# A four-layer message-passing kernel: layer ends in four column blocks over 128 partitions, six search buffers, four table store buffers

**Profile.** The page is one execution under the profiler, slowest core; times in us unless marked ns, Lnnn a source line. Parts: engine busy times, 40 slices in busy tenths (PEclk is TensorE's granted clock), DMA queues, the critical chain, the costliest instruction groups (busy, mean ns, idle before and its releaser), DMA issues. The chain is left out here.

```text
span 18193.1 us, 144547 instructions
## 1 busy us (share of the span) xinstructions
PE 6557.6 (36%) x33457; PEld 4939.4 (27%) x33457; DVE 12991.2 (71%) x18130; ACT 3214.3 (18%) x4566; POOL 12649.4 (70%) x13055
## 2 busy tenths in 40 slices
PE   0111111110345444444330000000006999989994
PEld 0000000000233333333320000000005777777773
DVE  4777777774699999998773333333327999999995
ACT  0000000000122222222001111111112222222221
POOL 3777777776677777777107777777776777777775
PEclk9999999997677777777555555555558999999997
DMA  4333333332111111110332222222212222222221
GB/s 111 97 97 94 98 96 98 98 99 52 25 28 27 28 28 27 28 27 22 123 119 58 58 59 59 58 59 58 59 42 49 52 54 51 54 51 54 52 53 29
DMA packets 815996, 1106.88 MB, mean 61 GB/s; under 512 B 441714, under 2 KB 577704, under 8 KB 802673
## 3 DMA queue, kind: packets, MB, share of 16 engines
q0 software_dynamic: 437600, 503.25, 12.8%
q1 hardware_dynamic: 302643, 403.03, 8.1%
q10 hardware_dynamic: 75474, 197.60, 2.9%
HBM read 714.37 MB, written 389.45 MB: 61 GB/s over the span
## 5 line engine op out<-in xcount | busy, mean ns | idle before, releaser
L1739 POOL DMA_INDIRECT s_arena<-d_t,s_arena x6250 | 5902.5, 944 | 2086.9 <-issue 2019.5
L1717 POOL DMA_INDIRECT s_arena<-d_t,s_arena x3125 | 3040.2, 973 | 1187.3 <-issue 915.1
L1694 POOL DMA_INDIRECT d_pay<-s_arena x3125 | 3026.9, 969 | 992.4 <-issue 933.9
L1455 PE MATMUL psall<-s_arena 128*128 128x500 bf16 x1875 | 873.4, 494 | 4188.3 <-DVE s_arena L540 3793.8
L1555 PE MATMUL psall<-s_w2r,s_arena 128*128 128x384 f32 x4750 | 1773.3, 507 | 5.4 <-DVE s_arena L973 4.5
L906 DVE TENSOR_TENSOR s_arena<-s_arena,psall 128x2400 f32<-128x2400 f32 x125 | 332.0, 2656 | 1733.8 <-DMA s_arena<-d_t,s_arena 1733.8
L1390 ACT ACTIVATE s_arena<-s_arena 128x800 f32<-128x800 f32 x250 | 428.6, 1714 | 6219.1 <-DVE s_arena L1103 6219.1
L1455 PEld LDWEIGHTS psall<-s_arena 128*128 128x128 bf16 x1875 | 199.1, 106 | 4759.1 <-DVE s_arena L540 4207.4
L1555 PEld LDWEIGHTS psall<-s_w2r,s_arena 128*128 128x128 f32 x4750 | 1431.6, 317 | 36.0 <-DVE s_arena L973 5.3
L1639 PE MATMUL psall<-s_tails,s_mfix 128*128 128x32 f32 x6 | 1.9, 412 | 3971.5 <-DVE s_tails L1111 3971.5
L982 DVE TENSOR_REDUCE s_arena<-s_arena 128x64 f32<-128x1024 f32 x1000 | 1399.5, 1410 | 0.0
(11 more groups left out here) (279 smaller groups left out, 17044.1 us busy)
## 6 DMA issues: line engine op xcount, KB each, us to landing
s_arena<-d_t,s_arena POOLq DMA_INDIRECT x9375, 2.5
d_scan<-s_arena ACTq DMA_DIRECT2D x375, 400.0 KB, 2.6
s_arena<-d_ew SPq DMA_DIRECT2D x126, 800.0 KB
s_arena<-d_pay SPq DMA_DIRECT2D x33, 1650.0 KB, 7.3
d_inj<-s_agg SPq DMA_DIRECT2D x125, 400.0 KB, 3.9
s_arena<-d_inj SPq DMA_DIRECT2D x125, 400.0 KB, 3.5
d_pay<-s_arena POOLq DMA_INDIRECT x3125, 2.2
d_pay<-s_agg SPq DMA_DIRECT2D x100, 429.0 KB, 3.0
```

The costliest lines, as they stand in the source:

```text
L1455: e.matmul(R5s[:, 0:4], lhsT, rhs[:, 0:4], start=start, stop=True, skip_group_check=True)
L1694: e.indirect_dma_start(pay_d, bass.IndirectOffsetOnAxis(ap=S1.adr[s4][:, t:t + 1], axis=0), S1.pay[s4][:, 33 * t:33 * t + 33], None).then_ ...
L1717: e.indirect_dma_start(L3.gb[s][:, t], None, T3_d, bass.IndirectOffsetOnAxis(ap=L3.idx[s][:, t:t + 1], axis=0)).then_inc(sem(f"g3_{s}"), 16)
L1739: e.indirect_dma_start(L.gb[s][:, t * L.CW:(t + 1) * L.CW], None, L.tab, bass.IndirectOffsetOnAxis(ap=L.idx[s][:, t:t + 1], axis=0)).then_ ...
```

**Old kernel.**

| | us |
|---|---|
| median of 3 runs | 18205.36 (18199.86 to 18211.12) |
| profiled execution, its own time | 18194.81 |
| its span | 18193.1 |
| VectorE busy | 12991.2 (71%) |
| GpSimd busy | 12649.4 (70%) |
| TensorE matmul busy | 6557.6 (36%) |
| ScalarE busy | 3214.3 (18%) |
| mean granted TensorE clock | 0.784 |

**Reference program.**

```python
x = _layernorm(x + _L0_gnn_ref(x, edge_index, edge_weight1, edge_attr_3, edge_attr_5, L0_gnn_W))
x = _layernorm(x + _L1_gnn_ref(x, edge_attr_2, L1_gnn_weight, edge_index))
x = _layernorm(x + _L2_gnn_ref(x, edge_index, edge_attr_2, L2_gnn_g, L2_gnn_mu, L2_gnn_sigma, L2_gnn_root, L2_gnn_bias))
x = _layernorm(x + _L3_gnn_ref(x, edge_weight, edge_attr_3, edge_index, L3_gnn_w1, L3_gnn_b1, L3_gnn_w2, L3_gnn_b2))

def _layernorm(x, axis=-1, eps=1e-05):
    m = jnp.mean(x, axis=axis, keepdims=True)
    v = jnp.var(x, axis=axis, keepdims=True)
    return (x - m) / jnp.sqrt(v + eps)

# every layer, with its own message:
...
out = jax.ops.segment_sum(msg, dst, num_segments=N)
```

**Modification.**

- The gathers and scatters of the layer ends and the loads of the search are issued over all 128 partitions instead of 125. Their indices in the three spare partitions are set beyond the bound (in the search to block 0), and the node array's spare partitions are cleared at the start, ahead of its load.
- The normalisation at a layer's end runs in four blocks of 24, 24, 24 and 28 columns. A block waits for its own gathers alone (in layer 1 for all), and its square root, stores and scatters follow by block.
- The search has six loads on the way instead of three, on six semaphores, and counts with one VectorE instruction, which compares and sums, instead of two.
- The node tables have four store buffers instead of two, and TensorE's transpose and ScalarE's copy of the next group come ahead of the matmuls of this one.

```diff
--- before.py
+++ after.py
...
@@ -207,7 +210,7 @@
         for layer in (0, 2):
             cv = Carve(16000 if layer == 0 else 0)
             S = 512 if layer == 0 else 384
-            tb[layer] = (cv(128), [cv(S) for _ in range(2)], [cv(NP) for _ in range(2)])
+            tb[layer] = (cv(128), [cv(S) for _ in range(4)], [cv(NP) for _ in range(2)])
 
 
         cv = Carve()
@@ -408,6 +411,7 @@
             e.scalar_tensor_tensor(out=lo_, in0=pos, scalar=100.0, in1=v, op0=ALU.mult, op1=ALU.add).then_inc(dv.up(), 1)
 
         def vector_setup(e):
+            e.memset(xs[96:P, :], 0.0).then_inc(dv.up(), 1)
             e.wait_ge(sem("ld_dst"), 16)
             e.tensor_copy(dstf, dsti).then_inc(dv.up(), 1)
             e.memset(mask[:, 0:1], 0.0).then_inc(dv.up(), 1)
@@ -460,16 +464,20 @@
 
         def vector_ends(e):
             e.tensor_copy(nid[0:NP], nidi[0:NP, :]).then_inc(dv.up(), 1)
+
+            e.memset(bcf, float(2 * E)).then_inc(dv.up(), 1)
+            e.memset(icf, float(2 * E)).then_inc(dv.up(), 1)
+            after(e)
             e.tensor_scalar(bcf[0:NP], cnt[0:NP, :], 1.0, 0.0, ALU.subtract, ALU.max).then_inc(dv.up(), 1)
+            after(e)
+            e.memset(bidx.bitcast(F32), 0.0).then_inc(dv.up(), 1)
             after(e)
             e.tensor_copy(bidx[0:NP], bcf[0:NP]).then_inc(dv.up(), 1)
             mk["bidx"] = dv.n
             for j in range(NJ):
-                e.wait_ge(sem(f"bg{j % 3}"), 16 * (j // 3 + 1))
+                e.wait_ge(sem(f"bg{j % 6}"), 16 * (j // 6 + 1))
                 after(e)
-                e.tensor_scalar(junk[0:NP, 0:BL], blk[j % 6][0:NP], nid[0:NP, j:j + 1], None, ALU.is_le).then_inc(dv.up(), 1)
-                after(e)
-                e.tensor_reduce(icf[0:NP, j:j + 1], junk[0:NP, 0:BL], AX.X, ALU.add).then_inc(dv.up(), 1)
+                e.tensor_scalar(junk[0:NP, 0:BL], blk[j % 6][0:NP], nid[0:NP, j:j + 1], 0.0, ALU.is_le, ALU.add, accum_out=icf[0:NP, j:j + 1]).then_inc(dv.up(), 1)
                 mk["blk", j] = dv.n
             after(e)
             e.scalar_tensor_tensor(out=cle[0:NP], in0=bcf[0:NP], scalar=float(BL), in1=icf[0:NP], op0=ALU.mult, op1=ALU.add).then_inc(dv.up(), 1)
...
@@ -1130,30 +1140,43 @@
                     e.scalar_tensor_tensor(out=agg[0:NP, :], in0=F1.tail[r][0:NP], scalar=cross[0:NP, r:r + 1], in1=agg[0:NP, :], op0=ALU.mult, op1=ALU.add).then_inc(dv.up(), 1)
                 after(e)
                 e.tensor_tensor(r3(xs), r3(xs), agg[0:NP, :].rearrange("p (c j) -> p j c", c=32), ALU.add).then_inc(dv.up(), 1)
-            elif layer == 2:
-                e.tensor_tensor(r3(agg), r3(agg), bj(rc), ALU.mult).then_inc(dv.up(), 1)
+            for b in range(4):
+                vector_norm(e, layer, b)
+
+        def vector_norm(e, layer, b):
+
+            j0, nj = PARTS[b]
+            X, A, Q = (a[0:NP, 32 * j0:32 * (j0 + nj)] for a in (xs, agg, ta))
+            X3, Q3 = (a.rearrange("p (j c) -> p j c", c=32) for a in (X, Q))
+            M, V, D = (a[0:NP, j0:j0 + nj] for a in (mean, var, sd))
+            each = lambda a: a.unsqueeze(2).to_broadcast([NP, nj, 32])
+            if layer != 1:
+                e.wait_ge(sem(f"ng_{b}"), 16 * nj * {0: 1, 2: 2, 3: 3}[layer])
+            if layer == 2:
+                A3 = A.rearrange("p (j c) -> p j c", c=32)
+                e.tensor_tensor(A3, A3, each(rc[0:NP, j0:j0 + nj]), ALU.mult).then_inc(dv.up(), 1)
                 after(e)
-                e.tensor_tensor(xs[0:NP, :], agg[0:NP, :], xr[0:NP, 0:NJ * 32], ALU.add).then_inc(dv.up(), 1)
-            else:
-                e.tensor_tensor(xs[0:NP, :], xs[0:NP, :], agg[0:NP, :], ALU.add).then_inc(dv.up(), 1)
-            after(e)
-            e.tensor_reduce(mean[0:NP, :], r3(xs), AX.X, ALU.add).then_inc(dv.up(), 1)
-            after(e)
-            e.tensor_scalar(mean[0:NP, :], mean[0:NP, :], 1.0 / 32, None, ALU.mult).then_inc(dv.up(), 1)
-            after(e)
-            e.tensor_tensor(r3(xs), r3(xs), bj(mean), ALU.subtract).then_inc(dv.up(), 1)
-            after(e)
-            e.tensor_tensor(ta[0:NP, :], xs[0:NP, :], xs[0:NP, :], ALU.mult).then_inc(dv.up(), 1)
-            after(e)
-            e.tensor_reduce(var[0:NP, :], r3(ta), AX.X, ALU.add).then_inc(dv.up(), 1)
-            after(e)
-            e.tensor_scalar(var[0:NP, :], var[0:NP, :], 1.0 / 32, LN_EPS, ALU.mult, ALU.add).then_inc(dv.up(), 1)
-            mk[layer, "var"] = dv.n
-            e.wait_ge(sem(f"sd{layer}"), 1)
-            e.reciprocal(sd[0:NP, :], sd[0:NP, :]).then_inc(dv.up(), 1)
-            after(e)
-            e.tensor_tensor(r3(xs), r3(xs), bj(sd), ALU.mult).then_inc(dv.up(), 1)
-            mk[layer, "xs"] = dv.n
+                e.tensor_tensor(X, A, xr[0:NP, 32 * j0:32 * (j0 + nj)], ALU.add).then_inc(dv.up(), 1)
+            elif layer != 1:
+                e.tensor_tensor(X, X, A, ALU.add).then_inc(dv.up(), 1)
+            after(e)
+            e.tensor_reduce(M, X3, AX.X, ALU.add).then_inc(dv.up(), 1)
+            after(e)
+            e.tensor_scalar(M, M, 1.0 / 32, None, ALU.mult).then_inc(dv.up(), 1)
+            after(e)
+            e.tensor_tensor(X3, X3, each(M), ALU.subtract).then_inc(dv.up(), 1)
+            after(e)
+            e.tensor_tensor(Q, X, X, ALU.mult).then_inc(dv.up(), 1)
+            after(e)
+            e.tensor_reduce(V, Q3, AX.X, ALU.add).then_inc(dv.up(), 1)
+            after(e)
+            e.tensor_scalar(V, V, 1.0 / 32, LN_EPS, ALU.mult, ALU.add).then_inc(dv.up(), 1)
+            mk[layer, "var", b] = dv.n
+            e.wait_ge(sem("sd"), 4 * layer + b + 1)
+            e.reciprocal(D, D).then_inc(dv.up(), 1)
+            after(e)
+            e.tensor_tensor(X3, X3, each(D), ALU.mult).then_inc(dv.up(), 1)
+            mk[layer, "xs", b] = dv.n
 
         def vector_program(e):
             vector_setup(e)
@@ -1200,18 +1223,25 @@
         def scalar_table(e, layer):
             _, st, xT = tb[layer]
             w = 128 if layer == 0 else 96
-            for g in range(25):
+
+            def turned(g):
+
                 s = g % 2
                 e.wait_ge(sem(f"t{layer}_tr"), g + 1)
                 if g > 1:
                     e.wait_ge(sem(f"t{layer}_mm"), 4 * (g - 1))
                 e.activation(xT[s], ps[6 + s][:, 0:NP], ACT.Copy).then_inc(sem(f"t{layer}_xT"), 1)
+
+            turned(0)
+            for g in range(25):
+                if g < 24:
+                    turned(g + 1)
                 for q in range(4):
                     n = 4 * g + q
                     e.wait_ge(sem(f"t{layer}_mm"), n + 1)
-                    if q == 0 and g > 1:
-                        e.wait_ge(sem(f"t{layer}_st{s}"), 16 * (g // 2))
-                    e.activation(st[s][0:NP, w * q:w * q + w], ps[n % 6][0:NP, 0:w], ACT.Copy).then_inc(sem(f"t{layer}_out"), 1)
+                    if q == 0 and g > 3:
+                        e.wait_ge(sem(f"t{layer}_st{g % 4}"), 16 * (g // 4))
+                    e.activation(st[g % 4][0:NP, w * q:w * q + w], ps[n % 6][0:NP, 0:w], ACT.Copy).then_inc(sem(f"t{layer}_out"), 1)
 
         def scalar_chunk1(e, c, i, k):
             i_ = 0 if i is None else i
...
@@ -1438,9 +1469,11 @@
             e.wait_ge(sem(f"ld_wt{layer}"), 16 * 3)
             for g in range(25):
                 s = g % 2
-                if g > 1:
-                    e.wait_ge(sem(f"t{layer}_xT"), g - 1)
-                e.transpose(ps[6 + s][:, 0:NP], xs[0:NP, 128 * g:128 * g + 128], ident[0:NP, 0:NP]).then_inc(sem(f"t{layer}_tr"), 1)
+                for h in ((0, 1) if g == 0 else (g + 1,)):
+                    if h > 1:
+                        e.wait_ge(sem(f"t{layer}_xT"), h - 1)
+                    if h < 25:
+                        e.transpose(ps[6 + h % 2][:, 0:NP], xs[0:NP, 128 * h:128 * h + 128], ident[0:NP, 0:NP]).then_inc(sem(f"t{layer}_tr"), 1)
                 e.wait_ge(sem(f"t{layer}_xT"), g + 1)
                 for q in range(4):
                     n = 4 * g + q
@@ -1679,10 +1712,10 @@
         def gpsimd_ends(e):
             e.wait_ge(dv.h, mk["bidx"])
             for j in range(NJ):
-                if j > 2:
-                    e.wait_ge(dv.h, mk["blk", j - 3])
+                if j > 5:
+                    e.wait_ge(dv.h, mk["blk", j - 6])
                 e.indirect_dma_start(
-                    blk[j % 6][0:NP], None, dblk, bass.IndirectOffsetOnAxis(ap=bidx[0:NP, j:j + 1], axis=0)).then_inc(sem(f"bg{j % 3}"), 16)
+                    blk[j % 6], None, dblk, bass.IndirectOffsetOnAxis(ap=bidx[:, j:j + 1], axis=0)).then_inc(sem(f"bg{j % 6}"), 16)
 
         def gpsimd_chunk1(e, c, i, k):
             s4 = k % 4
@@ -1754,19 +1787,22 @@
             if layer == 1:
                 for f in range(32):
                     e.indirect_dma_start(
-                        agg[0:NP, NJ * f:NJ * f + NJ], None, fold_d,
```

(66 more changed lines are left out.)

**Predicted.** GpSimd's indirect DMA issue was taken to bound the layer ends and nearly bound the search. Ends -186 us, search -125 us and second table about -20 us sum to -331 us, about 17,870 us, range 17,815 to 17,930.

**After the run.** Change in run time: -1.9%.

| | before | after |
|---|---|---|
| median of 8 runs, us | 18207.15 (18199.86 to 18217.23) | 17862.53 (17854.69 to 17869.45) |
| ratio | | 0.981 (0.9799 to 0.9821) |
| profiled execution, its own time | 18194.81 | 17881.67 |

A forecast was written before the change was run, and what follows sets the result against it.

The forecast's parts named there:

- the ends of all layers: Layer ends: GpSimd sets the pace; cheaper gathers and scatters, blocks and smaller last stores together give -186 us.
- Cheaper issue over 128 partitions in the ends: Layer ends: 300 gathers at 0.33 us less save 99 us, 100 scatters about 0.24 us each, 24 us.
- Blocks hide the normalisation: Layer ends: 24.7 us wait after layer 0 goes; last two save about 20 and 17 us, stores 6; layer 1 loses 4.
- The search: Search: with six loads on the way a column falls from 2.78 to 1.5 us, nearly bound by issue: -125 us.
- bytes in flight: Search: with table stores, these hold it back a little from the issue of 0.94 + 0.31 us; 1.5 us a column taken.
- the forecast's lesser case: Search stays bound by its DMA: only 60 us come from it, and the kernel takes 17,935 us.
- the row count: Search loads over 128 partitions instead of 125: counted as GpSimd's issue alone, 1254 ns before, 0.94 + 0.31 us after.
- Tables: Node tables: the first lies under the search and gives nothing; four buffers and the early turn save about 20 us in the second.
- The rival: Last quarter: shifted stages leave a tenth of TensorE's time at half clock, about 400 us back, 18,270 us; slower 0.02.

**Why the prediction was right.**

Forecast: 331 us less, 17,870 us. Measured: 344.6 us less, 17862.5 us. The main cause of the outcome is time taken off the stretches that wait for GpSimd's indirect DMAs: 148 us in the search and 174 us in the ends of layers 0, 2 and 3. The sum came out as near as it did partly by luck, since the errors of its terms have opposite signs: the search gave 23 us more than forecast and the second table 4 us more, the ends of all layers some 18 us less (186 us forecast, about 168 us in the trace).

**Cheaper issue over 128 partitions in the ends: right, forecast a little too high.** The forecast took 944 ns a gather from the edges' gathers over 128 partitions and saved 99 us on 300; it measured 84 us (492.6 us with gaps, then 408.6 us). These gathers took a median of 997 ns, not 944 ns, 16 us on 300, and the blocks beside them added 12.5 us (a mean of 1041 ns, but 999 ns with one block); gaps that got 14 us shorter made up for about half. The gathers of the ends are checked against a bound and those of the edges are not, but that the bound costs the 53 ns isn't shown: scatters over 125 partitions took 1187 ns both without a bound and with one. The scatters saved 23 us of 24 us forecast (153.0 us, then 129.9 us). With all of the ends' gathers and scatters back over 125 partitions the kernel took 17975.1 us, so this part is worth 117 us by the medians (100 us in the trace), the most of any single edit tried.

**Blocks hide the normalisation: right.** The forecast was 25 us after layer 0, 20 and 17 us after layers 2 and 3, 6 us for the stores, less 4 us in layer 1: 64 us. With one block the kernel took 17928.5 us, 62 us more in difference to the kernel before, and the trace puts 19, 20, 18 and -4 us on those stages, 54 us. GpSimd's wait of 25 us after layer 0 did go, but some 5 us of it came back as slower gathers and scatters beside the blocks, which the forecast did not have.

**The search: right in sign, its reason only half right.** The forecast said a column of 2.8 us would fall to 1.5 us, because three loads on the way and late hand-back of buffers kept GpSimd waiting; it gave 125 us. The search went from 282.7 to 134.9 us, 148 us: 1.32 us a column, near the 0.95 + 0.30 us that GpSimd needs for it, at 305 GB/s. What the forecast wanted to add for bytes in flight was hardly there: a landing did go to 5.9 us with six on the way, but behind the issue of others. So the forecast's lesser case, a search that stays bound by its DMA and gives only 60 us, did not come. The step that was mis-sized is the row count, which the forecast took for issue alone (1.25 us, then 0.94 us). In the kernel before, 128 partitions in the search alone, everything else kept, took the landing of a load from 6.1 to 3.8 us, the search from 283 to 209 us and the kernel down by 82 us. From the other side, with the changed kernel's search back over 125 partitions it took 178 us, 43 us more, of which the issue explains 26 us (0.265 us on each of 100 loads). With three loads on the way instead of six the search took 197 us, 62 us more, and with two counting instructions 157 us, 22.5 us more. These three overlap, since each shortens the same cycle of landing and count. Put in first, the rows are worth 74 us, the one counting instruction on top of them 12 us (208.7 to 197.1 us) and the six loads the last 62 us. Put in last, after 105 us from the other two, the rows are worth 43 us. So what the forecast named carried 74 to 105 us of the 148, and the rows the rest.

Why a load over 125 partitions is slower the trace tells in the main: it went out in fives. Each such load had 60 packets of two rows and 5 of one row, five times 25 rows, and row packets were most often under way five at once (104 of 279 us); over 128 partitions there were 64 packets of two rows, and in the kernel before with that edit alone sixteen at once were most common. The Trainium skill, page "DMA: Bandwidth & Descriptors", section "Why a DMA increments its semaphore by 16 and not by 1", says that a DMA is spread over the largest number of engines up to 16 that divides the outermost dimension of both its sides, with an exception for some direct copies issued by GpSimd. By that rule 128 rows go over 16 engines and 125 rows over 5, and the trace agrees, though its records don't name the engine. An estimate from a packet's median time (193 ns for two rows, 101 ns for one): 25 rows one after another take 2.4 us and 8 rows 0.8 us, so the split makes some 1.6 us of the 2.3 us between the landings. What the 132 packets of 8 B cost was not tried apart.

**Tables.** Forecast: nothing from the first, 20 us from the second. The second's results took 61.1 us from first to last and then 37.3 us, 24 us less. The first lies inside the search, and no run took its part away. Which of the buffers and the early turn did it wasn't tried.

**The rival.** The forecast's way to a slower kernel was a lasting half clock of TensorE in layer 3. It did not happen: the granted clock over the edges of layer 3 was 0.96 before and after.

**What to carry to other kernels.**

Where indirect DMAs set the pace, fill all 128 partitions, with harmless or out-of-bound indices in the spare rows: three more rows took 2.3 us off a landing and 0.27 us off each issue. Only 125 and 128 were tried here. Price an instruction by a row of its own kind, and ask what the other engines will do beside it (here 12.5 us on 300 gathers). Ask of a landing time, too, what part is the transfer's own before reading it as a matter of depth. In a stretch with one engine issuing and another consuming all of it at the end, blocks are worth about the consumer's chain less its last block: here 22.7 less 7.8 us, and 18 to 20 us an end were measured, with a smaller last store or scatters of ready blocks beside it.

**What the runs showed of the hardware.**

- Row count and packets: 125 rows of 2,500 B went as 224 packets, row packets most often five at once, and landed in 6.1 us; 128 rows went as 80, most often sixteen row packets at once, and landed in 3.8 us (three loads on the way in both). With six on the way the loads over 125 partitions moved some 210 GB/s at a DMA share of 0.7 to 0.8, those over 128 some 305 GB/s at 0.9.
- GpSimd's issue of an indirect DMA took longer beside some work of VectorE: a search load over 128 partitions 1187 ns beside the comparison and 946 ns with the one counting instruction, a gather of the ends a mean of 1041 ns with four blocks and 999 ns with one.
- A granted clock of 1.00 in a view can mean that there is no record. The views give 1.00 for layer 0's edges before (411 to 4336 us) and 0.51 after (265 to 4190 us), for 440 us of TensorE's work in 3925 us both times. But the clock records of the profile before begin only at 4314 us, and the same matmul took as long in both, as against layer 1, here from 5000 to 6000 us of the kernel before at a mean clock of 0.77 (layer 0 before, layer 0 after, layer 1 before):

```profile
L1455 PE MATMUL psall<-s_arena x623: 599/601/603, 410.7 to 4303.2; 128*128 128x500 bf16 x156
```

```profile
L1488 PE MATMUL psall<-s_arena x622: 598/601/603, 264.9 to 4156.8; 128*128 128x500 bf16 x156
```

```profile
L1455 PE MATMUL psall<-s_arena x322: 377/387/628, 4999.7 to 5998.3; 128*128 128x500 bf16 x161
```

  Where a record of the profile before says 1.00 (the level of 2.4 GHz), nearly all of these matmuls took 377 to 389 ns, where it says 0.50 (1.2 GHz) most took 602 to 628 ns. So in layer 0 both kernels ran at the level of 1.2 GHz, and the higher mean clock of the profile before, 0.784 against 0.677, is no difference in speed. What that level costs in layer 0 no run shows.
